# Router's weights of an attention and expert layer on Trainium2: transposed, sent and read back at an earlier place of the step

**Trace summary.** The page is one execution under the profiler, slowest core; times in us unless marked ns, Lnnn a source line. Parts: engine busy times, 40 slices in busy tenths (PEclk is TensorE's granted clock), DMA queues, the critical chain, the costliest instruction groups (busy, mean ns, idle before and its releaser), DMA issues.

```text
span 2947.9 us, 71971 instructions
## 1 busy us (share of the span) xinstructions
PE 2588.7 (88%) x26216; PEld 2406.7 (82%) x26216; DVE 2128.7 (72%) x5471; ACT 1671.5 (57%) x3623; POOL 1268.6 (43%) x1235
## 2 busy tenths in 40 slices
PE   5998898898898898898898898898898898898886
PEld 4888888888888888888888888888888888888785
DVE  5677777777777777777777777777777777777664
ACT  4555555565565565565565555555655555655542
POOL 4344444444444444444444444444444434434322
PEclk8699999999999999999999999999999999999998
DMA  8534434434434434434435444435344434444311
GB/s 151 86 71 90 85 84 88 86 82 89 85 81 91 85 81 91 84 81 91 82 83 92 82 83 92 80 84 93 80 84 91 79 85 87 84 84 85 69 49 35
DMA packets 262718, 247.94 MB, mean 84 GB/s; under 512 B 49744, under 2 KB 253656, under 8 KB 262368
## 3 DMA queue, kind: packets, MB, share of 16 engines
q1 hardware_dynamic: 262368, 243.34, 42.7%
HBM read 114.45 MB, written 22.90 MB: 47 GB/s over the span
## 4 chain that ended last, share of the span: by engine, by line
PE 55%; DMA 18%; ACT 9%; SPq 7%; issue 6%; POOL 3%; DVE 1%; ACTq 0%; POOLq 0%; DVEq 0%
DMA wB<-w_scr 18%; PE ps_o L710 11%; PE ps_d L495 9%; PE ps_d L496 7%; PE ps_d L497 7%; SPq L479 5%; PE ps_o L721 3%; PE ps_m L670 3%; ACT v_blk L833 3%; PE ps_s L690 3%; POOL s_act L1330 3%; PE ps_m L672 3%; ACT KD L824 3%; ACT probs L844 2%; PE ps_s L692 2%
## 5 line engine op out<-in xcount | busy, mean ns | idle before, releaser
L1080 DVE TENSOR_REDUCE mx<-ps_m 128x16 f32<-128x512 f32 x1024 | 701.2, 685 | 317.9 <-PE ps_m L672 313.4
L710 PE MATMUL ps_o<-v_blk,probs 128*128 128x68 f32 x4096 | 711.7, 295 | 5.5 <-ACT probs L844 3.8
L844 ACT ACTIVATE probs<-ps_s 128x512 f32<-128x512 f32 x1024 | 589.9, 588 | 130.3 <-PE ps_s L692 128.5
L710 PEld LDWEIGHTS ps_o<-v_blk,probs 128*128 128x128 f32 x4096 | 607.1, 210 | 6.6 <-ACT probs L844 4.5
L670 PE MATMUL ps_m<-KS,QS 96*128 96x128 bf16 x2048 | 367.7, 232 | 257.7 <-ACT KD L824 256.2
L670 PEld LDWEIGHTS ps_m<-KS,QS 96*128 96x128 bf16 x2048 | 209.9, 103 | 271.1 <-ACT KD L824 256.4
L690 PE MATMUL ps_s<-QS,KS 106*128 106x128 bf16 x2048 | 361.3, 230 | 44.5 <-ACT probs L844 39.1
L1351 POOL TENSOR_TENSOR h_lo<-h,h_hi 128x512 fp32r<-128x512 f32 x64 | 81.5, 1273 | 716.2 <-ACT h_hi L812 716.2
L672 PE MATMUL ps_m<-KD,QS 96*128 96x128 bf16 x2048 | 365.4, 232 | 0.0
L692 PE MATMUL ps_s<-QS,KD 106*128 106x128 bf16 x2048 | 353.4, 226 | 0.0
L1336 POOL TENSOR_TENSOR x_res<-x_res,s_act 128x512 f32<-128x512 f32 x64 | 108.8, 1700 | 520.0 <-DVE s_act L1179 520.0
(11 more groups left out here) (140 smaller groups left out, 7358.9 us busy)
## 6 DMA issues: line engine op xcount, KB each, us to landing
KS<-parts SPq DMA_DIRECT2D x384, 128.0 KB, 4.6
QS<-parts SPq DMA_DIRECT2D x384, 128.0 KB, 4.7
wB<-w_scr SPq DMA_DIRECT2D x128, 256.0 KB, 4.8
gates<-g_scr SPq DMA_DIRECT2D x64, 384.0 KB, 4.4
v_dil<-v_scr SPq DMA_DIRECT2D x256, 68.0 KB
x_in<-in_L_attn_x_dram SPq DMA_DIRECT2D x64, 256.0 KB, 2.9
x_res<-in_L_attn_x_dram SPq DMA_DIRECT2D x64, 256.0 KB, 3.4
out_dram<-x_res SPq DMA_DIRECT2D x64, 256.0 KB, 2.2
```

The lines of the kernel that those rows point to most:

```text
L710: mm = nc.tensor.matmul(bank[:, at:at + 4 * VW], pr[:, 1, :], v_blk[:, i, k * HP + j, :, :].rearrange("p g w -> p (g w)"), start=True, sto ...
L844: nc.scalar.activation(probs[:, t % PROBS, :, :, :].rearrange("p k n q -> p (k n q)"), ps_s[t % 2][:, :], ACT.Exp).then_inc(exp_done, 1)
L1080: nc.vector.tensor_reduce(mx[:, i, j, :, :].rearrange("p k s -> p (k s)"), ps_m[t % 2][:, :].rearrange("p (s n) -> p s n", n=ND), AX_X, AL ...
```

**Starting point.**

| what | value |
|---|---|
| median of 3 runs | 2951.45 us (2948.16 to 2951.77) |
| the profiled execution, its own time | 2949.74 us |
| its span in the trace | 2947.9 us |
| TensorE busy | 2588.7 us, 88% |
| VectorE busy | 2128.7 us, 72% |
| ScalarE busy | 1671.5 us, 57% |
| GpSimd busy | 1268.6 us, 43% |
| mean granted clock of TensorE | 0.91 |
| largest part of the chain that ended last | DMA wB<-w_scr, 18% |

**Task.**

```python
h = layernorm(x) * (1 + ca) + sa
x = x + ga * attention(h)              # 16 heads; own segment and dilated near ones
h = layernorm(x) * (1 + cb) + sb
logits = h @ gate_w                    # [rows, 8]
topv, topi = top_k(logits, 2)
w = softmax(topv)                      # the router's weights
u = einsum('bnd,edr->bner', h, Wu)
v = einsum('bnd,edr->bner', h, Wv)
s = silu(u) * v
Y = einsum('bner,erd->bned', s, Wo)
out = sum over the two chosen experts of w * Y
x = x + gb * out
```

**Change tried.** The weights are transposed and copied in place 0 of the step, not place 1. The loads of `wB` stand directly behind the store of `w_scr`, ahead of the loads of near values and of the maxima, and are cut into four DMAs of half the size with one semaphore for each half of the experts. GpSimd's multiply stands in place 4, ahead of K's split, not in place 5 behind it, and each half waits for its own half of `wB`. The experts' output on VectorE is written at the end of place 10, not at the start of place 11.

```diff
--- before.py
+++ after.py
@@ -241,7 +241,7 @@
         wt_done = sem("wt_done")
         wt_evac = sem("wt_evac")
         w_out = sem("w_out")
-        wb_in = sem("wb_in")
+        wb_in = [sem("wb_in0"), sem("wb_in1")]
         down_done = sem("down_done")
         sm_done = sem("sm_done")
         ss_done = sem("ss_done")
@@ -426,8 +426,16 @@
                                  ).then_inc(res_loaded, 16)
                 if on(p - 2):
                     wait_apart(sp, wt_evac, p - 1, settled)
-                    wait_apart(sp, wb_in, 32 * (p - 2), settled)
+                    for i in range(2):
+                        wait_apart(sp, wb_in[i], 32 * (p - 2), settled)
                     sp.dma_start(w_scr, wT).then_inc(w_out, 16)
+                    wait_apart(sp, w_out, 16 * (p - 1), settled)
+                    wait_apart(sp, s3_done, 2 * (p - 2), settled)
+                    for i in range(2):
+                        for half in range(2):
+                            sp.dma_start(wB[half * RANK:(half + 1) * RANK, 2 * i:2 * i + 2, :],
+                                         bass.AP(w_scr.tensor, (4 * i + half) * 2 * P, [[0, RANK], [4 * P, 2], [1, 2 * P]])
+                                         ).then_inc(wb_in[i], 16)
                 if on(p):
                     wait_apart(sp, v_out, 16 * done(p + 1), settled)
                     wait_apart(sp, vblk_done, 2 * p, settled)
@@ -436,13 +444,6 @@
                     wait_apart(sp, v_out, 16 * done(p + 2), settled)
                     wait_apart(sp, vblk_done, 2 * p + 1, settled)
                     load_near_v(0, v_slot(p + 1))
-                if on(p - 2):
-                    wait_apart(sp, w_out, 16 * (p - 1), settled)
-                    wait_apart(sp, s3_done, 2 * (p - 2), settled)
-                    for half in range(2):
-                        sp.dma_start(wB[half * RANK:(half + 1) * RANK, :, :],
-                                     bass.AP(w_scr.tensor, half * 2 * P, [[0, RANK], [4 * P, 4], [1, 2 * P]])
-                                     ).then_inc(wb_in, 16)
                 if on(p):
                     maxima(p, u, 1)
                 a = (u + 3) % RING
@@ -733,7 +734,7 @@
 
 
 
-                    if t == 1 and on(p - 2):
+                    if t == 0 and on(p - 2):
                         weights_transposed(p - 2)
                     if t == 1 and on(p + 3):
                         x_transposed(p + 3, (u + 3) % RING)
@@ -892,6 +893,8 @@
             def step(p, u):
                 for t in range(16):
 
+                    if t == 0 and on(p - 2):
+                        wt_copy(p - 2)
                     if t == 0 and on(p - 1):
                         own_copy(p - 1, 6)
                     if t >= 4 and t % 2 == 0 and on(p):
@@ -902,8 +905,6 @@
                         high_copy(p + 3, 0)
                     if t == 2 and p in (-2, -1):
                         near_rows(p + 4)
-                    if t == 1 and on(p - 2):
-                        wt_copy(p - 2)
                     if t in (6, 7) and on(p - 2):
                         s_copy(p - 2, t - 6)
 
@@ -1232,8 +1233,6 @@
                         max_parts(p + 1, 0)
                     if t == 9 and on(p - 1):
                         norm2(p - 1, u + 1)
-                    if t == 11 and on(p - 2):
-                        experts_out(p - 2, u)
                     if t == 11 and on(p - 1):
                         dve.wait_ge(g_evac, p)
                         low_part(flat(g_lo[:, :, :]), flat(g32[:, :, :]), flat(g_hi[:, :, :]), g_split)
@@ -1251,6 +1250,8 @@
                         normalise(p, (t - 5) // 2)
                     if on(p + 1):
                         maxima(p + 1, t)
+                    if t == 10 and on(p - 2):
+                        experts_out(p - 2, u)
                     if t == 1 and on(p - 1):
                         normalise(p - 1, 7)
 
@@ -1326,7 +1327,7 @@
 
             def expert_weight(p, i):
                 pool.wait_ge(s2_done, 2 * p + i + 1)
-                pool.wait_ge(wb_in, 32 * (p + 1))
+                pool.wait_ge(wb_in[i], 32 * (p + 1))
                 nc.gpsimd.tensor_tensor(s_act[:, i, :], s_act[:, i, :],
                                         wB[:, 2 * i:2 * i + 2, :].rearrange("p e t -> p (e t)"),
                                         ALU.mult).then_inc(s3_done, 1)
@@ -1342,9 +1343,6 @@
 
             def step(p, u):
                 for t in range(16):
-                    if t == 5 and on(p - 2):
-                        for i in range(2):
-                            expert_weight(p - 2, i)
                     if t == 1 and on(p + 3):
                         pool.wait_ge(h_evac, p + 4)
                         wait(pool, qkv_done, 3 * (p + 3))
@@ -1366,6 +1364,9 @@
                             pool.wait_ge(osum_done, 2)
                         clear_own_rows(p + 2)
                         pool.wait_ge(setup_p, BLOCKS_CLEAR + p + 3)
+                    if t == 4 and on(p - 2):
+                        for i in range(2):
+                            expert_weight(p - 2, i)
                     if t in (4, 6) and on(p + 3):
                         qk_parts(p + 3, (t - 4) // 2)
                     if t == 8 and on(p - 1):
```

**Predicted.** The prediction took a chain, weights through DRAM to GpSimd, ScalarE and TensorE, not a full engine, to bound the kernel. 2951 - 355 = 2596 us, with 60 us given back, made 2655 us, between 2590 and 2800 us.

**After the run.** Change in run time: -7.7%.

The kernel after takes 2722.83 us (median of 4 runs, 2722.03 to 2725.4) against 2949.8 us before on the same chip: ratio 0.9233, 95% interval 0.9217 to 0.9249, 227 us less.

What follows compares the result with a forecast made beforehand.

Steps and rivals of the forecast that it cites:

- The wait and its removal: ScalarE's wait for GpSimd's product before sT_hi, 2.9 us a step; an earlier load and multiply remove most, 185 us.
- The clock: Behind TensorE's wait for KD the clock falls to 0.50; with a shorter wait it mostly stays up, up to 170 us.
- The forecast for a clock that still falls: The case that TensorE's clock still falls after the change: about 2770 us in place of 2655 us.
- The 60 us given back for new waits: Waits on VectorE and ScalarE that come up in place of the removed ones: 60 us added back.
- The way to the other side: Near values behind 512 KB of wB land over 3 us late for ScalarE: about 2965 us; slower with 0.04.

**Why the prediction was right in its direction and range, and 68 us too low in the time.**

The main cause of the 227 us is that TensorE no longer waits so long for the copies of the near keys, which stood on ScalarE behind the wait for the experts' product. Before, ScalarE waited 189.4 us for the product and TensorE 256.2 us for the near keys; after, 9.7 and 117.0 us. TensorE's idle time fell by 161.6 us and its busy time, for the same matmuls, by 66.0 us; this sums to the 227.6 us that the span lost. The product came early enough because the weights did: against GpSimd's other work of the step their last load lands 7.3 us sooner, and the multiply stands ahead of K's split.

- *The wait and its removal (predicted 64 x 2.9 = 185 us): right, slightly too large.* ScalarE's wait for the product shrank by 180 us. TensorE's two waits on ScalarE, for KD and for the exponentials just ahead of it, were 256.2 and 39.1 us before and 117.0 and at most 1 us after, some 177 us less. About 15 us came back as a wait of `down` for sT_lo. Total idle time fell by 162 us.
- *What brought it: two of the three moves.* With the multiply put back behind K's split the kernel took 2789.35 us, with the loads put back behind the near values 2837.32 us, and with the transposition put back alone 2722.74 us, no different from the full change. The prediction had the transposition and the load start the loads 2.5 us sooner together, and they do start 3.0 us sooner, of which 1.5 us remain without the transposition; only the load's place counted. It also shortened the way itself: at equal size every second load lands some 7 us after its issue behind the near values and 3.1 us after it ahead of them, which the prediction did not see. The cut into halves was never undone by itself.
- *The clock (predicted up to 170 us, since with 1 to 2 us of wait it "should mostly stay up"): this is the part that failed.* The size of the clock's price was right: with TensorE kept at work in the wait by matmuls whose product is overwritten, and nothing else changed, the kernel before took 2776 us, 172 us less. The wait that the change left was also as forecast, 1.6 us in the sample step, but it did not keep the clock up. The clock still fell to the lower level (1.2 GHz) in 52 of 54 steps, for 3.4 us and no longer 6.8. With that last wait filled too the kernel after took 2632 us, so 91 us of the price were still being paid and only 172 - 91 = 81 us had been gained. The two kernels with filled waits differ by 144 us, which is the share of the wait without the clock. That 144 and 81 us make up the measured difference follows from the four times and is no check of its own; the split by idle and busy time (162 and 66 us) differs from it by some 16 us, and why was not looked into. The forecast for a clock that still falls, about 2770 us, booked none of the 81 us: it took the price as paid in full or not at all.
- *The 60 us given back for new waits: wrong in its reason.* New waits cost some 15 us. That the prediction missed by 68 us and not by more is in part luck: this term stood in for part of the clock that was not won.
- *The way to the other side, near values that land too late: did not come.* Behind the loads of wB the near values kept ScalarE waiting 3.9 us in the whole run.

That the wait for the near keys came from ScalarE's order is shown by the kernel before with the copies sT_hi moved behind them: the wait fell from 256.2 to 76.0 us with wB as late as ever. But that kernel still took 2903.64 us, since `down` then waited 155.4 us for the same product. The product had to come earlier, and a new order of the copies was no substitute. What part of that result is due to this edit's own delay of the copies was not separated. The multiply's new place was not tried without the earlier load either; but in the sample step before, GpSimd had ended the first part of K's split and then stood 1.64 us for the weights, so a place ahead of that split could not by itself have brought the product earlier.

The Trainium skill, "TensorE: Matmul & The Clock Gate", section "HAM oscillation — how this bites in real kernels", says that a wait for data that comes back with each tile can send the clock down each time, so that the transition is paid over and over. The traces agree, with a wait for another engine in the place of the data: the clock falls once in each step before and in 52 of 54 steps after, and is at its lower level for 15.2% and 8.0% of the time between 600 and 2400 us.

**What to carry to other kernels.**

This case suggests four things. A wait on an engine that works in order is paid by whatever stands behind it: look on past the instruction that waits to the one that another engine needs, and move the producer of the awaited data, its load's place in the queue and its place on its own engine, until it lies ahead of the demand. Count a TensorE wait that recurs in every step twice, as idle time and as work at the lower clock, and do not book the second part as won because the wait is shorter; a few matmuls to be overwritten, put into the wait, tell its price in one run. Once a load lands before its consumer's engine is free, an earlier start buys nothing.

**What the runs showed of the hardware that was not expected.**

- In the sample step after, TensorE waited 1.62 us, worked for 1 us, waited 0.42 us and went back to work, and the clock fell while it was working again (0.68 in 1446 to 1447 us). With the first of these waits filled it did not fall (mean clock 0.985, 0.0% at half clock), though the second kind of wait remained.
- The stretches at the lower clock came in three lengths in the kernels read between 300 and 2500 us: 3.4, 6.8 and 10.2 us. It was 6.8 us in all 50 steps before, 3.4 us in all 52 after, 3.4 us in 37 and 6.8 us in 16 with the multiply behind K's split, and all three with the loads late and with the copies sT_hi behind the near keys. So a shorter wait gave back clock in jumps, half of the stretch here, and neither all nor nothing.
- Of four loads of 128 KB that followed four other transfers of 68 KB, the two for partitions 64 to 127 landed after medians of 7.2 and 7.0 us, the two for partitions 0 to 63 after 3.2 and 3.3 us. Issued ahead of those transfers, all four took 3.0 to 3.1 us. In the kernel before, the two loads of 256 KB have medians of 4.3 and 8.6 us in the same way. Why one half alone is slow was not tried.
- VectorE's instructions with all their tiles in SBUF took longer or shorter as GpSimd's work moved. The scaling x_in had a mean of 422 ns before, 562 ns after, 855 ns with the multiply behind K's split and 1033 ns with the late loads; its extremes in that last kernel are 401 and 1517 ns. The sum into x_res went from 1006 ns before to 1407 ns after, and the difference sT_lo from 1042 to 853 ns. The maxima, which are reductions and read PSUM, stayed at 685 ns in all of them. The Trainium skill, "SBUF — State Buffer", section "Who interferes with whom", says that a VectorE operation of certain modes, or with two SBUF inputs beside a GpSimd operation that reads SBUF, shares a pair of ports with GpSimd, and that reductions do not. The means are in line with that; no run here isolated it.
